# A two-layer graph network on one Trainium2 core: edge tables loaded first, node rows five chunks ahead of edge rows, the first attention gathers one stage earlier

## The chip, the core and the metric

The kernel runs on one core of one Trainium2 chip. The metric is the device time of one execution in microseconds (us). The kernel before took 3258.1 us, the median of three runs (3253.19 to 3259.97).

A core has five engines with their own instruction streams: TensorE (PE, matrix products), VectorE (DVE), ScalarE (ACT), GpSimd (POOL) and SyncE (SP). They meet only through semaphores. Transfers are issued by an engine and carried out by 16 DMA engines. Here SP issues the plain transfers and POOL issues the indirect ones, which gather or scatter 128 rows each by a column of indices.

## The reference, cut to what matters

N = 50000 nodes of 128 features, E = 50000 edges sorted by `dst`.

```python
h = relu(layernorm(x))                          # per node row
xt = h @ W.T + bias                             # W, bias, a_src, a_dst: mixes of 3 slices by coeffs
alpha = leaky_relu(sum(xt[src] * a_src) + sum(xt[dst] * a_dst))   # 4 heads
alpha = softmax of alpha over the edges of one dst
x = x + segment_sum(xt[src] * alpha, dst)       # layer 1: attention
h = relu(layernorm(x))
mask = sigmoid(relu(h[src] @ W1[:128] + h[dst] @ W1[128:] + b1) @ W2 + b2)
agg = sum over the edges of one src of mask * h[dst] / sum of mask
x = x + relu((0.5 * h + 0.5 * agg) @ Wl + bl)   # layer 2 (h alone for nodes without edges)
```

## The kernel before, in words

`program` (L1764) runs parts one after the other. Each is an `nc.Block`: all engines start it together and meet at its end.

1. `constants` (L214): SP loads twelve weight tables (L247), DVE mixes the three slices and PE folds them into `k.proj`. About 0 to 14 us.
2. `edges_in` (L302): SP loads `e.src`, `e.dst` and `prev` (L325). `prev` is `dst` shifted by one edge, so that DVE can compare each edge with the one ahead of it and write into `flag` whether `dst` is unsorted (L337 to L341). Edge p * 392 + t lies in partition p, column t, so the tables have 127 full partitions and one short one.
3. `edges_sorted` (L350): a sort inside an `If` on `flag`. With these inputs it is jumped over. GpSimd's `iota` at L376 stands ahead of the `If`.
4. `edge_marks` (L466): DVE derives tables from `e.dst` and `e.src`, among them `dst_pick` (L497), the indices of the gathers in the next part.
5. `nodes_in` (L547): the stage that this change is mostly about. It goes over chunks of 128 x 10 rows, 40 of them (the last has 80 node rows and 2 edge columns). Chunk c has two halves. The node half loads 1280 rows of `x`, normalizes, transposes and multiplies them and stores `by_src` (660 KB) and `pairs` (1300 KB). The edge half gathers the rows `x[dst]` of ten edge columns (L622, one indirect transfer per column, on POOL), treats them alike and stores `by_dst` (660 KB).
6. `attention` (L815): 28 chunks of 14 edge columns. POOL gathers `by_src` rows (`pick`, L880) and scatters results (`put_rows`, L887). DVE does the scans.
7. `joints`, `messages`, `nodes_out`: the rest. The change doesn't touch them.

In `nodes_in` every engine walks the chunks with `node_chunks` (L109), which hands `body` the chunk `now` and those up to `lead` ahead of it. There are NB = 5 buffers. DVE does `statistics` of chunk c + 2, then `keep` of chunk c (four groups), then `keep_scores` of chunk c (L712). ACT and PE work on the same groups between them. On SP the body for chunk c is

```python
wait_apart(sp, k.sp_past, stored[coming.buf], 48 * coming.turn)    # L597, coming = c + 4
sp.dma_start(pair_rows[...], coming.rows(x, ...))                  # L598
... wait mul_kept; store by_src and pairs                          # L602 to L604
... wait e_kept; store by_dst                                      # L605, L606
```

Chunk c + 4 has the buffers of chunk c - 1, so the wait of L597 is for all three stores of the chunk just before. POOL waits for the same count (L620) before it gathers edge chunk c into the buffers of c - 5.

Of the kernel before, what the change touches and what calls it, by code (L numbers as in the profile page):

```python
# [125 lines left out]

def edge_chunks(eng, body):
# [28 lines left out]
class Const:  # L156


    def __init__(self, m):
# [13 lines left out]
        self.eps = m.sb("eps", [P, 1])  # L173
        self.pool_past = m.sem("pool_past")
# [19 lines left out]

class Edges:
# [18 lines left out]
def constants(nc, m, k, coeffs, lin_weight, lin_bias, att_src, att_dst, w1, b1, w2, b2, wl, bl):  # L214
    w_all = m.sb("w_all", [P, SLICES, D])
    col_all = m.sb("col_all", [P, 3, SLICES])
    mix = m.sb("mix", [P, SLICES])
    w_mix = m.sb("w_mix", [P, D])
    cols = m.sb("cols", [P, 3])
    eye_att = m.sb("eye_att", [P, D + 2 * HEADS])  # L220
    bias_wide = m.sb("bias_wide", [P, P])
    ps_w = m.ps("ps_w")
    ps_b = m.ps("ps_b")
    loaded, filled, drawn, mixed, spread, folded, kept = (
        m.sem("const_loaded"), m.sem("const_filled"), m.sem("const_drawn"), m.sem("const_mixed"),
        m.sem("const_spread"), m.sem("const_folded"), m.sem("const_kept"))

    with nc.Block() as block:
        @block.sync
        def _(sp):  # L230
            loads = [
                (w_all[:, :, :], lin_weight.rearrange("b o i -> o b i")),
                (col_all[:, 0, :], lin_bias.rearrange("b o -> o b")),
                (col_all[:, 1, :], att_src.rearrange("b q h c -> (q h c) b")),
                (col_all[:, 2, :], att_dst.rearrange("b q h c -> (q h c) b")),
                (mix[:, :], coeffs.unsqueeze(0).to_broadcast([P, SLICES])),
# [8 lines left out]
            with nc.allow_non_contiguous_dma(reason="small weights, once"):  # L245
                for to, of in loads:
                    sp.dma_start(to, of).then_inc(loaded, 16)  # L247
            wait_apart(sp, k.sp_past, loaded, 16 * len(loads))
            sp.sem_inc(kept, 1)

        @block.gpsimd
        def _(pool):
            wait_apart(pool, k.pool_past, filled, 1)
            nc.gpsimd.affine_select(out=k.ident[:, :], in_=k.ones[:, :], pattern=[[-1, P]], compare_op=ALU.is_equal,
                                    fill=0.0, base=0, channel_multiplier=1).then_inc(drawn, 1)
            nc.gpsimd.affine_select(out=k.before[:, :], in_=k.ones[:, :], pattern=[[1, P]], compare_op=ALU.is_gt,
                                    fill=0.0, base=0, channel_multiplier=-1).then_inc(drawn, 1)
            nc.gpsimd.affine_select(out=k.upto[:, :], in_=k.ones[:, :], pattern=[[-1, P]], compare_op=ALU.is_ge,
                                    fill=0.0, base=0, channel_multiplier=1).then_inc(drawn, 1)
            nc.gpsimd.iota(k.trash[:, :], pattern=[[0, 1]], base=N, channel_multiplier=1,  # L260
                           allow_small_or_imprecise_dtypes=True).then_inc(drawn, 1)
            wait_apart(pool, k.pool_past, drawn, 4)

        @block.vector
        def _(v):
            v.memset(k.ones[:, :], 1.0).then_inc(filled, 1)
            v.memset(k.eps[:, :], EPS)
            v.memset(eye_att[:, :], 0.0).then_inc(spread, 1)
            v.wait_ge(kept, 1)

            v.tensor_scalar(w_mix[:, :], w_all[:, 0, :], mix[:, 0:1], None, op0=ALU.mult).then_inc(mixed, 1)
            v.tensor_scalar(cols[:, :], col_all[:, :, 0], mix[:, 0:1], None, op0=ALU.mult).then_inc(mixed, 1)
            for b in range(1, SLICES):
                v.wait_ge(mixed, 2 * b)
                v.scalar_tensor_tensor(out=w_mix[:, :], in0=w_all[:, b, :], scalar=mix[:, b:b + 1], in1=w_mix[:, :],
                                       op0=ALU.mult, op1=ALU.add).then_inc(mixed, 1)
                v.scalar_tensor_tensor(out=cols[:, :], in0=col_all[:, :, b], scalar=mix[:, b:b + 1], in1=cols[:, :],
                                       op0=ALU.mult, op1=ALU.add).then_inc(mixed, 1)
            v.wait_ge(mixed, 2 * SLICES)
            v.wait_ge(spread, 1)  # L280
            v.wait_ge(drawn, 1)
            for h in range(HEADS):
                rows = slice(CH * h, CH * h + CH)
                v.tensor_copy(eye_att[rows, D + h:D + h + 1], cols[rows, 1:2])
                v.tensor_copy(eye_att[rows, D + HEADS + h:D + HEADS + h + 1], cols[rows, 2:3])
            v.tensor_copy(eye_att[:, 0:D], k.ident[:, :])
            v.tensor_scalar(bias_wide[:, :], k.ones[:, :], cols[:, 0:1], None, op0=ALU.mult).then_inc(spread, 1)
            v.wait_ge(folded, 2)
            v.tensor_copy(k.proj[:, :], ps_w[:, 0:D + 2 * HEADS])
            v.tensor_copy(k.proj_bias[:, :], ps_b[:, 0:D + 2 * HEADS]).then_inc(kept, 1)  # L290
            v.wait_ge(kept, 2)

        @block.tensor
        def _(pe):
            pe.wait_ge(spread, 2)
            pe.matmul(ps_w[:, 0:D + 2 * HEADS], w_mix[:, :], eye_att[:, :], start=True, stop=True).then_inc(folded, 1)
            pe.matmul(ps_b[:, 0:D + 2 * HEADS], bias_wide[:, :], eye_att[:, :], start=True, stop=True).then_inc(folded, 1)

def edges_in(nc, m, k, e, src, dst, flag):  # L302

    prev = m.sb("prev", [P, T], I32)
# [239 lines left out]

def nodes_in(nc, m, k, e, x, by_src, by_dst, pairs, spent):  # L547

# [1278 lines left out]
```

## Time and profile before

| | us |
|---|---|
| median of three runs | 3258.1 |
| the profiled execution | 3261.86 |
| its span, first to last instruction | 3260.1 |
| first indirect gather of `nodes_in` begins | 49.51 |
| DVE begins in `attention` | 601.00 |
| busy: POOL | 2187.0 (67%) |
| busy: DVE | 1989.1 (61%) |
| busy: PE | 1300.5 (40%) |
| busy: ACT | 1191.6 (37%) |

The busy share is a mean over stages that are limited by different things. A row with an `x` count is a group of instructions. In the timeline the columns are start, busy time, engine, line, operation, and in square brackets how long the engine sat idle before it and what ended that. "SPq" is SP's issue of a transfer. "issue" as a releaser means that the engine waited for nothing that the profile shows. For POOL's gathers that is the time between two issues of descriptors.

### The profile page before, as it was taken

The page shows a single profiled execution, that of the slowest core. Times are in us where ns is not written, and L with a number is a line of the kernel's source. Part 1 is how long each engine was busy: PE and PEld are TensorE (multiplying, and loading weights), DVE is VectorE, ACT ScalarE, POOL GpSimd, SP SyncE. Part 2 cuts the span into 40 slices and gives each one's busy share as a digit, 9 for nine tenths or more (in the row PEclk, how much of TensorE's full clock was granted, in tenths as well). Part 3 has the DMA queues.
Part 4 walks back from the last instruction along what each step waited for, and adds up shares of the span by engine and source line. Part 5 has one row for each costly group of instructions (what it writes and reads, how often), then busy time and mean ns, then how long its engine had stood idle before and what let it go on. Part 6 is the DMA issues. An engine that isn't in the chain of part 4 may idle for free. (4 is left out here: it accounts for less than half of the span.)

```text
span 3260.1 us, 35764 instructions
## 1 busy us (share of the span) xinstructions
PE 1300.5 (40%) x8254; PEld 1185.4 (36%) x8254; DVE 1989.1 (61%) x5877; ACT 1191.6 (37%) x2702; POOL 2187.0 (67%) x1974
## 2 busy tenths in 40 slices
PE   0888788311221112211125343333433434320776
PEld 0788778311121112211114333233332333320555
DVE  3667776577767777777746454444544445430999
ACT  1777777333333333333312212122121221211887
POOL 3767776377777777777646888888888888874000
PEclk9888888655556555655556665666666666655999
DMA  2687888543344434443322333333334444433996
GB/s 75 249 295 296 303 309 305 184 137 127 127 137 138 140 127 135 128 149 126 110 76 53 61 62 63 60 62 62 61 62 68 80 82 77 82 41 70 294 324 204
DMA packets 332371, 451.70 MB, mean 139 GB/s; under 512 B 43004, under 2 KB 272054, under 8 KB 327316
## 3 DMA queue, kind: packets, MB, share of 16 engines
q1 hardware_dynamic: 219220, 313.43, 27.9%
q0 software_dynamic: 113088, 137.57, 21.8%
q8 instruction: 24, 0.39, 0.0%
q14 instruction: 39, 0.32, 0.0%
HBM read 209.39 MB, written 261.01 MB: 144 GB/s over the span
## 5 line engine op out<-in xcount | busy, mean ns | idle before, releaser
L1374 POOL DMA_INDIRECT sums<-me_out,me_to x392 | 635.1, 1620 | 153.4 <-issue 115.0
L887 POOL DMA_INDIRECT node_pairs<-at_out,put_at x392 | 413.0, 1054 | 145.5 <-issue 118.8
L880 POOL DMA_INDIRECT at_src<-by_src,src_at x392 | 373.5, 953 | 157.5 <-issue 109.1
L1367 POOL DMA_INDIRECT me_prod<-node_pairs,me_at x392 | 388.7, 992 | 128.3 <-issue 118.8
L622 POOL DMA_INDIRECT dst_rows<-in_x_dram,in_dst_at x392 | 370.3, 945 | 154.3 <-issue 112.7
L1086 PE MATMUL at_ps_t<-ident,at_h 128*128 128x128 f32 x392 | 102.5, 406 | 831.8 <-ACT at_h L1067 739.3
L1086 PEld LDWEIGHTS at_ps_t<-ident,at_h 128*128 128x128 f32 x392 | 72.2, 212 | 847.8 <-ACT at_h L1067 847.4
L1578 PE MATMUL me_ps_q<-w_dst,me_turned 128*128 128x128 f32 x784 | 142.1, 345 | 378.4 <-DVE me_prod L1497 378.4
L1439 DVE SCALAR_TENSOR_TENSOR me_same<-me_ps_r,me_keys,upto 128x128 f32<-128x128 f32 x392 | 115.4, 348 | 272.3 <-PE me_ps_r L1556 272.2
L1578 PEld LDWEIGHTS me_ps_q<-w_dst,me_turned 128*128 128x128 f32 x784 | 130.7, 255 | 388.6 <-issue 385.1
L1589 PE MATMUL me_ps_v<-me_msg,me_same 128*128 128x130 f32 x784 | 173.8, 354 | 202.9 <-DVE me_msg L1510 202.9
L1589 PEld LDWEIGHTS me_ps_v<-me_msg,me_same 128*128 128x128 f32 x784 | 150.8, 264 | 211.0 <-issue 181.4
L1491 DVE TENSOR_TENSOR me_to<-me_to_f,me_spill 128x14 int32<-128x14 f32 x28 | 4.9, 174 | 343.5 <-DMA sums<-me_out,me_to 343.4
L1710 ACT ACTIVATE no_mixed<-no_x,no_small 128x128 f32<-128x128 f32 x391 | 165.6, 485 | 70.0 <-DVE no_small L1678 70.0
L786 PE MATMUL ps_a<-proj,turned 128*128 128x132 f32 (+1 forms) x782 | 177.1, 313 | 0.0
L1531 ACT ACTIVATE me_turned<-me_ps_t 128x512 f32<-128x512 f32 x112 | 60.9, 544 | 309.8 <-PE me_ps_t L1567 309.5
L787 PE MATMUL ps_b<-w_src,turned 128*128 128x128 f32 (+1 forms) x782 | 172.9, 308 | 0.0
L1537 ACT ACTIVATE me_held<-me_logit,b 128x14 f32<-128x14 f32 x28 | 7.7, 276 | 437.9 <-DVE me_logit L1504 437.9
L737 ACT ACTIVATE src_rows<-pair_rows,small 128x128 f32<-128x128 f32 x391 | 167.0, 490 | 0.6 <-DVE small L673 0.6
L1040 DVE TENSOR_TENSOR at_out<-at_ps_p,b 128x512 f32<-128x512 f32 x112 | 67.4, 623 | 161.7 <-PE at_ps_p L1096 160.1
L1067 ACT ACTIVATE at_h<-at_out,at_small 128x128 f32<-128x128 f32 x392 | 153.8, 480 | 27.1 <-DVE at_small L1018 27.1
L1543 ACT ACTIVATE me_out<-me_ps_v 128x390 f32<-128x390 f32 (+1 forms) x140 | 66.5, 475 | 244.8 <-PE me_ps_v L1591 196.8
(259 smaller groups left out, 4604.9 us busy)
## 6 DMA issues: line engine op xcount, KB each, us to landing
node_pairs<-pair_rows SPq DMA_DIRECT2D x39, 1300.0 KB
at_dst<-by_dst SPq DMA_DIRECT2D x28, 924.0 KB, 6.6
by_src<-src_rows SPq DMA_DIRECT2D x39, 660.0 KB
by_dst<-dst_rows SPq DMA_DIRECT2D x39, 660.0 KB
sums<-zeros SPq DMA_DIRECT2D x28, 910.0 KB, 4.5
no_total<-sums SPq DMA_DIRECT2D x39, 650.0 KB, 7.0
h_rev<-at_h SPq DMA_DIRECT2D x28, 896.0 KB, 3.8
me_h<-h_rev SPq DMA_DIRECT2D x196, 128.0 KB, 2.1
```

The source lines that it names most:

```text
L622: pool.indirect_dma_start(dst_rows[coming.buf][:, j, 0:D], None, x[:, :], bass.IndirectOffsetOnAxis(dst_at[coming.buf][:, j:j + 1], 0)).th ...
L737: act.activation(src_rows[ch.buf][0:p, j, 0:D], pair_rows[ch.buf][0:p, j, 0:D], ACT.Relu, bias=s[0:p, 7, j:j + 1], scale=s[0:p, 6, j:j + 1])
L786: pe.matmul(ps_a[b][0:p, i * XT:(i + 1) * XT], turned[b][:, i, 0:p], k.proj[:, 0:XT], start=True, stop=True)
L787: ins = pe.matmul(ps_b[b][0:p, i * D:(i + 1) * D], turned[b][:, i, 0:p], k.w1_src[:, :], start=True, stop=True)
L880: pool.indirect_dma_start(src_rows[b][:, j, :], None, by_src[:, :], bass.IndirectOffsetOnAxis(src_at[b][:, j:j + 1], 0)).then_inc(picked[b ...
L887: pool.indirect_dma_start(pairs[:, :], bass.IndirectOffsetOnAxis(put_at[b][:, j:j + 1], 0), out_rows[b][:, j, :], None, bounds_check=N - 1 ...
L1086: ins = pe.transpose(ps_t[:, i * P:(i + 1) * P], h_rows[b][:, EC - 1 - (j + i), :], k.ident[:, :])
L1367: pool.indirect_dma_start(prod[b][:, j, :], None, halves[:, :], bass.IndirectOffsetOnAxis(at_in[b][:, j:j + 1], 0)).then_inc(picked[b], 16)
L1374: pool.indirect_dma_start(sums[:, :], bass.IndirectOffsetOnAxis(at_out[b][:, i:i + 1], 0), out[b][:, i, :], None, compute_op=ALU.add).then ...
L1578: ins = pe.matmul(ps_q[g % 2][:, i * D:(i + 1) * D], turned[g % 2][:, i, :], k.w1_dst[:, :], start=True, stop=True)
L1589: ins = pe.matmul(into, same[b][:, j + i, :], msg[:, j + i, :], start=True, stop=not two)
L1710: ins = act.activation(mixed[ch.buf][0:p, j, :], x1[ch.buf][0:p, j, 0:D], ACT.Relu, bias=s[0:p, 5, j:j + 1], scale=s[0:p, 4, j:j + 1])
```

## The change

It has six parts.

- **A. Opening.** `constants` and `edges_in` become one block, `opening`. SP loads the edge tables first, each in 112 + 15 partitions and the short row. `prev` is gone: DVE compares columns of `dst_f` with their left neighbours, and only the last edge of each partition is loaded again, as a column `ahead` (112 + 15 elements). The twelve weight loads are issued from ACT, and nothing in this block waits for them.
- **B.** The `iota` ahead of the sort goes into the `If`.
- **C.** `edge_marks` goes. `dst_pick` is made at the start of `nodes_in`. The other marks are made by DVE in the body whose `soon` is slot 41 (`MARKS_AT`). Mixing and folding the weights is done by DVE and PE at the start of `nodes_in`, after the indices of the first gathers.
- **D.** `nodes_in` walks 45 slots (`lagged_chunks`): slot n has node chunk n and edge chunk n - 5. Five slots at the start have node rows only, five at the end edge rows only.
- **E.** `stored` counts the two node stores (32 a turn), a new `e_stored` the edge store (16). SP's wait ahead of the next `x` load is for `stored`, POOL's wait ahead of a gather for `e_stored`.
- **F.** The first 14 gathers of `attention` are issued by POOL at the end of `nodes_in`, after a wait that all `by_src` and `pairs` rows are stored. `attention` blanks less of `peak`, `total` and `acc`.

The core of the diff:

```diff
+LAG = NB
+def lagged_chunks(eng, body, lead):
+    def at(n):
+        if not 0 <= n <= NCHUNKS + LAG:
+            return None
+        return Slot(n, n % NB, chunk(n), chunk(n - LAG))
...
+def opening(nc, m, k, e, src, dst, flag, coeffs, lin_weight, ...):
+    EVEN = 112
...
+            for to, of in [(e.dst[0:EVEN, :], rows(dst)[0:EVEN, :]),
+                           (e.dst[EVEN:P - 1, :], rows(dst)[EVEN:P - 1, :]),
+                           (e.dst[P - 1:P, 0:REST], dst[LAST_FULL:E].unsqueeze(0))]:
+                sp.dma_start(to, of).then_inc(dst_in, 16)
+                sp.dma_start(ahead[1:EVEN + 1, :], rows(dst)[0:EVEN, T - 1:T]).then_inc(dst_in, 16)
+                sp.dma_start(ahead[EVEN + 1:P, :], rows(dst)[EVEN:P - 1, T - 1:T]).then_inc(dst_in, 16)
...
+            wait_apart(sp, k.sp_past, src_in, 48)
+        @block.scalar
+        def _(act):
...
+                    act.dma_start(to, of).then_inc(k.weights_loaded, 16)
...
-            v.memset(e.src[:, :], 0)
-            v.memset(e.dst[:, :], PAD_DST)
-            v.memset(prev[:, :], 0).then_inc(blank, 1)
-            v.wait_ge(loaded, 16 * 7)
+            v.memset(e.dst[96:P, :], PAD_DST)
+            v.memset(e.src[96:P, :], 0)
...
-            nc.gpsimd.iota(number_i[:, :], pattern=[[1, RADIX]], base=0, channel_multiplier=0).then_inc(numbered, 1)
             with pool.If(pool.value_load(flag[0:1, 0:1], min_val=0, max_val=P) != 0):
+                nc.gpsimd.iota(number_i[:, :], pattern=[[1, RADIX]], base=0, channel_multiplier=0).then_inc(numbered, 1)
...
 # nodes_in, SP
-                    wait_apart(sp, k.sp_past, stored[coming.buf], 48 * coming.turn)
+                if coming and coming.node:
+                    wait_apart(sp, k.sp_past, stored[ch.buf], 32 * ch.turn)
...
+                if now and now.edge:
+                    ch = now.edge
+                    wait_apart(sp, k.sp_past, e_kept, ch.c + 1)
+                    sp.dma_start(by_dst[:, bass.ds(ch.c * NC, columns(ch)), :],
+                                 dst_rows[ch.buf][:, 0:columns(ch), :]).then_inc(e_stored[ch.buf], 16)
-            node_chunks(sp, body, lead=4, buffers=NB)
+            lagged_chunks(sp, body, lead=4)
 # nodes_in, POOL
-                    wait_apart(pool, k.pool_past, stored[coming.buf], 48 * coming.turn)
+                    wait_apart(pool, k.pool_past, e_stored[coming.buf], 16 * coming.turn)
...
+            for h in range(NB):
+                wait_apart(pool, k.pool_past, stored[h], 32 * uses(h, NB))
+            first.pick(pool, k, by_src, 0, 0)
 # nodes_in, DVE
+            v.tensor_scalar(e.dst_pick[:, 0:T], e.dst_f[:, :], float(N - 1), None, op0=ALU.min).then_inc(limited, 1)
+            for b in range(NB):
+                indices(b, b)
+            for b in range(2):
+                first.indices(v, e, b, b)
+            weights()
...
+                if soon and isinstance(soon.n, int) and soon.n == MARKS_AT:
+                    marks()
 # attention, POOL
-            pick(0, 0, 0)
             with pool.Fori(0, ECHUNKS // 2 - 1) as t:
```

The order of instructions on SP (its issues of transfers) for the first chunks of `nodes_in`. Before:

```order
L598 DMA pair_rows<-in_x_dram 128x10x128 x5
L604 DMA by_src<-src_rows 128x1320 [waits in_mul_kept]
L604 DMA node_pairs<-pair_rows 128x2600
L606 DMA by_dst<-dst_rows 128x1320 [waits in_e_kept]
L598 DMA pair_rows<-in_x_dram 128x10x128 [waits in_stored0]
L604 DMA by_src<-src_rows 128x1320 [waits in_mul_kept]
L604 DMA node_pairs<-pair_rows 128x2600
L606 DMA by_dst<-dst_rows 128x1320 [waits in_e_kept]
```

Now, from the same place, with slots 3 and 4 (node rows only) and slot 5 (the first with an edge half):

```order
L595 DMA pair_rows<-in_x_dram 128x10x128 [waits in_stored2]
L601 DMA by_src<-src_rows 128x1320 [waits in_mul_kept]
L601 DMA node_pairs<-pair_rows 128x2600
L595 DMA pair_rows<-in_x_dram 128x10x128 [waits in_stored3]
L601 DMA by_src<-src_rows 128x1320 [waits in_mul_kept]
L601 DMA node_pairs<-pair_rows 128x2600
L595 DMA pair_rows<-in_x_dram 128x10x128 [waits in_stored4]
L601 DMA by_src<-src_rows 128x1320 [waits in_mul_kept]
L601 DMA node_pairs<-pair_rows 128x2600
L605 DMA by_dst<-dst_rows 128x1320 [waits in_e_kept]
```

The `by_dst` store of chunk c has moved from slot c to slot c + 5, and `in_stored` no longer counts it.

On POOL, around the end of `nodes_in`. Before:

```order
L622 DMA dst_rows<-in_x_dram,in_dst_at 128x128 [waits in_stored4,in_indexed]
L622 DMA dst_rows<-in_x_dram,in_dst_at 128x128
L591 UNCONDITIONAL_BRANCH
L875 UNCONDITIONAL_BRANCH [waits barrier_Pool_Activation_PE_DVE_SP_gather]
L880 DMA at_src<-by_src,src_at 128x132 [waits at_indices]
L880 DMA at_src<-by_src,src_at 128x132 x13
```

Now:

```order
L622 DMA dst_rows<-in_x_dram,in_dst_at 128x128 [waits in_e_stored4,in_indexed]
L622 DMA dst_rows<-in_x_dram,in_dst_at 128x128
L266 DMA at_src<-by_src,src_at 128x132 [waits in_stored3,in_stored4,in_stored2,at_indices,in_stored1,in_stored0]
L266 DMA at_src<-by_src,src_at 128x132 x13
L587 UNCONDITIONAL_BRANCH
L975 UNCONDITIONAL_BRANCH [waits barrier_Pool_Activation_PE_DVE_SP_gather]
```

The first fourteen gathers of `attention` stand ahead of the barrier instead of behind it, and behind a wait for the node stores alone.

## Rows read from the trace of the kernel before

**Rows 1.** Window of `nodes_in`: length, busy time of each engine, granted clock, DMA share, GB/s.

```profile
49.00:601.00 552.00, 426.37 (x3131) 413.42 (x3131) 360.87 (x1631) 383.94 (x1140) 370.33 (x392) 0.85 0.78 283
```

**Rows 2.** Timeline of the opening.

```profile
16.04 2.93 SPq L325 DMA_DIRECT2D e_src<-in_src_dram  x2
...
35.41 0.36 DVE L334 CAST e_dst_f<-e_dst 128x392 f32<-128x392 int32 x1 [19.40 <-DMA prev<-in_dst_dram]
...
40.07 0.06 DVE L486 MEMSET first<- 128x1 f32 x1 [2.40 <-PEq L373]
...
49.51 1.17 POOL L622 DMA_INDIRECT dst_rows<-in_x_dram,in_dst_at  x1 [10.87 <-DVE in_dst_at L631]
```

**Rows 3.** DMA of the first 60 us: GB/s in 40 slices of 1.5 us; one issue.

```profile
GB/s 0 131 4 103 73 86 1 0 0 0 0 14 17 25 25 25 24 24 48 122 24 24 25 4 0 0 5 0 0 0 0 0 0 0 84 298 311 297 291 293
...
col_all<-in_L_gnn_att_dst_dram SPq DMA_DIRECT2D x1, 1.5 KB, 2.3
```

**Rows 4.** Waits of SP, 100 to 550 us: total, times, longest.

```profile
SPq L80 <- DMA by_dst<-dst_rows: 259.0, 28, 10.7
...
SPq L604 <- DVE pair_rows L686: 5.5, 2, 3.2
```

**Rows 5.** Timeline of SP over one chunk.

```profile
521.33 0.57 SPq L598 DMA_DIRECT2D pair_rows<-in_x_dram  x1
...
523.59 1.51 SPq L606 DMA_DIRECT2D by_dst<-dst_rows  x1
533.86 0.57 SPq L598 DMA_DIRECT2D pair_rows<-in_x_dram  x1
```

**Rows 6.** Windows of two microseconds inside that chunk.

```profile
521.00:523.00 2.00, 2.00 (x19) 1.86 (x18) 0.89 (x6) 2.00 (x7) 0.94 (x1) 1.00 0.23 58
...
529.00:531.00 2.00, 2.00 (x16) 2.00 (x16) 1.04 (x2) 0.66 (x2) 1.39 (x3) 0.75 0.99 410
```

**Rows 7.** POOL's gathers of `nodes_in` and their waits, whole run.

```profile
L622 POOL DMA_INDIRECT dst_rows<-in_x_dram,in_dst_at x392: 938/945/1165, 49.5 to 562.3; - x196
  issue: 112.7, 365
  DMA by_dst<-dst_rows: 30.4, 25
```

**Rows 8.** DVE's end of one chunk and its next wait for a gather.

```profile
494.97 2.02 DVE L523 BATCH_NORM_STATS2 stats<-pair_rows 128x6 f32<-128x128 f32 x10
...
505.18 0.20 DVE L698 TENSOR_TENSOR dst_rows<-e_scores,proj_bias 128x40 f32<-128x40 f32 x1
...
509.33 2.03 DVE L640 BATCH_NORM_STATS2 stats<-dst_rows 128x6 f32<-128x128 f32 x10 [2.01 <-DMA dst_rows<-in_x_dram,in_dst_at]
...
518.95 0.20 DVE L698 TENSOR_TENSOR dst_rows<-e_scores,proj_bias 128x40 f32<-128x40 f32 x1
```

**Rows 9.** The start of the stage: first statistics, first stores.

```profile
55.93 2.03 DVE L523 BATCH_NORM_STATS2 stats<-pair_rows 128x6 f32<-128x128 f32 x10 [6.67 <-DMA pair_rows<-in_x_dram]
...
99.47 0.40 SPq L604 DMA_DIRECT2D by_src<-src_rows  x1
```

**Rows 10.** The end of the stage on DVE.

```profile
592.02 0.17 DVE L698 TENSOR_TENSOR dst_rows<-e_scores,proj_bias 128x8 f32<-128x8 f32 x1
...
601.00 0.25 DVE L931 COPY src_at<-e_src 128x14 int32<-128x14 int32 x2 [8.81 <-PEq L591]
```

**Rows 11.** The start of `attention`: DVE and POOL.

```profile
604.02 1.57 DVE L944 MEMSET zeros<- 128x1820 f32 x1 [0.33 <-issue]
...
620.42 0.25 DVE L964 TENSOR_TENSOR score<-at_src,at_dst 128x56 f32<-128x56 f32 x1 [14.08 <-DMA at_src<-by_src,src_at]
...
651.03 1.03 POOL L887 DMA_INDIRECT node_pairs<-at_out,put_at  x1 [13.38 <-DVE at_out L1040]
```

**Rows 12.** Issues of `at_dst`, page, part 6: KB each, us to landing.

```profile
at_dst<-by_dst SPq DMA_DIRECT2D x28, 924.0 KB, 6.6
```

**Rows 13.** Waits of POOL, 600 to 1600 us.

```profile
POOL node_pairs L887 <- DVE at_out L1040: 13.4, 1, 13.4
```

More of the change, by code:

```diff
@@ new lines, in body @@
+                if now and now.node:
+                    ch = now.node
+                    part = (slice(0, ch.parts), slice(0, ch.tiles))
+                    wait_apart(sp, k.sp_past, mul_kept, ch.c * NGROUPS + ch.groups())
+                    for table, rows, width in ((by_src, src_rows, XT), (pairs, pair_rows, PAIR)):
+                        sp.dma_start(ch.rows(table, slice(0, width)), rows[ch.buf][part]).then_inc(stored[ch.buf], 16)
+                if now and now.edge:
[3 more added lines that the diff above has]
+                                 dst_rows[ch.buf][:, 0:columns(ch), :]).then_inc(e_stored[ch.buf], 16)
@@ new lines, in norm @@
+            def norm(slot, g):
+                node, edge, s = slot.node, slot.edge, small[slot.buf]
+                if node and g < node.groups():
+                    p = node.parts
+                    q, b, j0, n = node.group(g)
+                    for j in range(j0, j0 + n):
+                        ins = act.activation(src_rows[node.buf][0:p, j, 0:D], pair_rows[node.buf][0:p, j, 0:D], ACT.Relu,
+                                             bias=s[0:p, 7, j:j + 1], scale=s[0:p, 6, j:j + 1])
+                    ins.then_inc(norm_done, 1)
+                if edge and g < edge.groups():
+                    j0, n = edge_group(edge, g)
+                    for j in range(j0, j0 + n):
+                        ins = act.activation(centred[edge.buf][:, j, :], dst_rows[edge.buf][:, j, 0:D], ACT.Relu,
+                                             bias=s[:, 8, NC + j:NC + j + 1])
+                    ins.then_inc(e_norm_done, 1)
@@ new lines, in multiply @@
+            def multiply(slot, g):
+                node, edge = slot.node, slot.edge
+                if node and g < node.groups():
+                    p = node.parts
+                    q, b, j, n = node.group(g)
+                    pe.wait_ge(turn_kept, q + 1)
+                    wait_past(pe, mul_kept, q - 1)
+                    for i in range(n):
+                        pe.matmul(ps_a[b][0:p, i * XT:(i + 1) * XT], turned[b][:, i, 0:p], k.proj[:, 0:XT], start=True, stop=True)
+                        ins = pe.matmul(ps_b[b][0:p, i * D:(i + 1) * D], turned[b][:, i, 0:p], k.w1_src[:, :], start=True, stop=True)
+                    ins.then_inc(mul_done, 1)
+                if edge and g < edge.groups():
+                    q, b, _, _ = edge.group(g)
+                    j, n = edge_group(edge, g)
+                    pe.wait_ge(e_turn_kept, q + 1)
+                    if g == 0:
+                        wait_past(pe, e_read, edge.c)
+                    for i in range(n):
+                        ins = pe.matmul(ps_s[:, (j + i) * HEADS:(j + i + 1) * HEADS], e_turned[b][:, i, :],
+                                        k.proj[:, XT:XT + HEADS], start=True, stop=True)
+                    ins.then_inc(e_mul_done, 1)
@@ L824, in attention @@
     assert NT % 2 == 0
-    src_rows = [m.sb(f"at_src{i}", [P, EC, XT]) for i in range(2)]
+    src_rows, picked, ready = first.rows, first.picked, first.ready
     dst_rows = [m.sb(f"at_dst{i}", [P, EC, XD]) for i in range(2)]
```

517 lines of the change are left out of this document (259 added, 258 removed).

## The prediction

> **What bounds the kernel now.** I read the windows by stage first, then for the two stages that the change touches the waits of each engine, and last the timeline at the places where one stage hands over to the next.
>
> The opening takes 49.5 us in which almost nothing flows. DVE waits 19.4 us for the edge tables [rows 2], and the slices of 1.5 us show why: the tables trickle in at 24 or 25 GB/s, while the weights before them came at up to 131 [rows 3]. A table of 127 rows of 1568 bytes (199 KB) takes 7.8 us at that pace, and `src` and `dst` come one behind the other.
>
> `nodes_in` takes 551.5 us from the first gather at 49.51 to DVE's start in `attention` at 601.00 [rows 2, 10]. No engine fills it: PE is busy 426 of 552, POOL 370, DVE 361, and DMA has a share of 0.78 [rows 1]. What paces it is SP. In 450 us SP waited 28 times for the stores of the chunk just before, 9.25 us each, and only 5.5 us for DVE [rows 4]. A chunk reads so: `x` load at 521.33, the three stores until 523.59 + 1.51, then nothing until all three have landed and the next load goes at 533.86 [rows 5]. So DMA runs at 410 GB/s in one part of a chunk and at 58 in another [rows 6]. DVE had finished the chunk at 519.15, 4.4 us before SP issued its last store [rows 8, 5].
>
> POOL stands right beside that bound. A gather takes 0.945 us and 0.309 us to the next [rows 7], 1.25 together, 12.5 for a chunk of ten. From 49.5 to 562.3 there are 391 steps; at 1.25 they need 490 us, so 23 us are lost, and the 30.4 us of waits for `by_dst` stores hold these. The mean chunk is 512.8 / 39.1 = 13.1 us. DVE in turn waits for gathers, 2.0 us at 509.33; a chunk in which it doesn't wait takes it 505.30 - 494.97 = 10.3 us [rows 8] (it starts the next chunk right after the 505.18 row).
>
> In `attention` POOL waits once for DVE, 13.4 us, and from 651.03 on it issues without a gap [rows 11, 13]. So whatever brings that first scatter forward brings the end forward, and the parts behind it are the same code.
>
> **Part by part.** The sum is made against the profiled execution, 3261.86 us (span 3260.1). That is 3.8 us above the median of 3258.1.
>
> *A, B, C, opening.* The blanking is done at about 1.9 us instead of 16.0 (0.9 us of smaller memsets after a start at 0.9). Five issues for `dst` and `ahead` at 0.5 us follow, and the last is the 15-element one. A transfer of 4-byte elements landed 2.3 us after its issue [rows 3], so DVE goes on at about 6.8. The check of the order took 35.41 to 37.67, and from there to DVE's first row behind the sort 2.40 [rows 2]; both stay, so DVE is in `nodes_in` at 11.5. One min over 392 columns, one index copy and POOL's start take about 1.2: the first gather is at 12.7 instead of 49.5, a gain of 36.8. I take 36.5. Loads of 112 rows are not in this trace. The lower bound is that they trickle as those of 127 do: two tables of 7.8 us, a gain of 21. The upper bound is 38, since the issues and the check remain. The weights' mixing is 5 us of DVE work that lies between the first gather and the landing of the first `x` rows, which took 6.4 us [rows 2, 9]; without that cover it would cost at most those 5. The twelve issues on ACT, the `iota` and the `src` loads lie beside DVE's wait and check; I cost them at nothing, 1 us if `src` lands behind the check. The 8 us of marks are put beside edge slots in which DVE waits for gathers; if it doesn't wait there, they cost 8.
>
> How many engines serve a load decides the lower bound. The trace has the 127-row loads at 24 to 25 GB/s, and 128-row loads at 131. The Trainium skill, page "DMA: Bandwidth & Descriptors", section "Why a DMA increments its semaphore by 16 and not by 1", says that such a transfer is split over the largest number of engines up to 16 that divides its partitions: one for 127, sixteen for 112, fifteen for 15. By that rule the split costs nothing and the gain is the 36.5; if it were wrong for 112, the gain would be 21.
>
> *D, E, the stage.* Three terms: POOL's start, its pace, the drain.
>
> Start: POOL fills the five buffers in 62.5 us. Then it needs the `by_dst` store of edge chunk 0, which is now in slot 5. Slot 0 starts 6.4 us after the first gather; three statistics of about 4 us and four groups of about 2 make its store 20 us later (bound: 43.5 before, with the gathers' waits in it [rows 9]). Slots with node rows only queue 2.6 of the 3.26 MB, so I scale SP's wait of 9.25 to 7.5 and add 1.7 of issues: 9.2 a slot. The stores of slot 5 go at 6.4 + 20 + 5 x 9.2 = 72.4 and land 10 later, at 82.5. POOL idles 20 us. Bounds: 0, and 39 if each of the five slots takes a full 13.
>
> Pace: SP now waits only for the node stores, which are queued ahead of `by_dst`, so about 2 us less, and DVE is not what it waits for. The 0.65 MB left in flight still flows: 3.9 MB a chunk with the gathers is 9.6 us at the 410 GB/s of rows 6. SP's loop falls to about 11, DVE needs 10.3, and POOL's 12.5 is the slowest. The gap of 4.4 us between DVE's end and SP's last store is what covers POOL's 23 us of waits. What is late next is POOL itself. So 342 gathers take 427.5 us, and POOL issues the last one at 62.5 + 20 + 427.5 = 510 after its first, instead of 513.7. Bound above: the chunk stays at 13.1, 34 x 0.6 = 20 us more.
>
> Drain: before, 563.2 to 601.0, 37.8 us for the stores of four chunks [rows 7, 10]. Now node rows are long stored, and three edge-only slots are left. DVE's edge half is about half of 10.3, so 5 a slot, 15, with 2 for the gather's landing, 4 for the last store's, 1 for the barrier: 22. Bounds 18.5 (POOL's fourteen new gathers take 17.5) and 38. The wait ahead of these gathers has nothing behind it but them, and the node stores landed some slots before.
>
> Stage: 510 + 22 = 532 against 551.5, a gain of 19.5.
>
> *F, attention.* From DVE's start to the first scatter 50.0 us [rows 11]. Now set-up is 4.6 - 1.7 = 2.9 (the rows to 605.59, less a smaller memset of `acc` and the index copies), then `at_dst` has to come, 6.6 us [rows 12], instead of the gathers until 620.42. From there to the scatter 30.6 stay. 40.1 against 50.0, a gain of 10. Bounds: 7 (a stream half as slow again) and 14 (one that lands in 2.3, as the small transfer of rows 3).
>
> Sum: 36.5 + 19.5 + 10 = 66. 3261.86 - 66 = 3195.9 profiled, and 3258.1 - 66 = 3192 as a median.
>
> **Rivals.**
> 1. *The pace doesn't move* (3209). SP's wait for the node stores ends little earlier, since `by_dst` of the slot before shares the engines, or POOL's loop over five buffers stays as long. For it: the 3.26 MB still pass one queue. Against: the 58 GB/s windows [rows 6]. 17 us lost: 3209.
> 2. *112-row loads trickle too* (3207). 15 us lost.
> 3. *Better than forecast* (3175). The node-only slots run at 7 us and three groups overlap more than I count, so that POOL idles 8 us, and the drain hides under the fourteen gathers (18.5): 15 to 17 us won.
> 4. *Slower than before* (3277). Every slot costs its 13 us whatever is in it, because the chain statistics, normalizing, transposing, storing sets it. Then 45 slots stand for 40: five more are 65 us, against 36.5 + 10 won elsewhere, so +18.5 and 3277. It decides where the ten half slots average over 13 - (65 - 46.5) / 10 = 11.2 us. For it: PE's busy share of 0.77 at a granted clock of 0.85 [rows 1]. Against: the last chunks of before, without gathers, already ran faster than 13 (37.8 us for four), and a half slot has half of DVE's and ACT's rows.
>
> **How the numbers follow.** Chances: forecast 0.52, rival 1 0.18, rival 2 0.05, rival 3 0.20, rival 4 0.05. The forecast's own range is 3182 to 3202. For 8 in 10 the range takes in rivals 1, 2 and 3 with some slack for their terms: 3168 to 3218. A measurement of this kernel tells 0.2%, 6.5 us, from no change. All cases but rival 4 are faster by more: faster 0.95, same 0.02, slower 0.03 (rival 4 with fewer slots at full length ends inside 0.2% or on the fast side).
>
> **What would show it.** The first gather near 13 us, with DVE waiting 5 us and not 20 for the edge tables. One idle stretch of POOL of about 20 us after fifty gathers, and hardly any wait for `by_dst` later; SP waiting for DVE's `mul_kept` or `e_kept` more than for stores. POOL's last gather of the stage near 523, `attention` near 545, its first scatter 40 us later, and POOL without a wait behind it. It is wrong if POOL's chunks stay near 13 us, if the slots at either end take 11 or more, or if the first gather comes after 25.

## The result, and the profile after

The changed kernel takes 3219.35 us (median of four runs, 3216.8 to 3220.24), the kernel before 3256.5 (four runs, 3253.19 to 3259.97). The ratio is 0.9885, with a 95% interval of 0.9869 to 0.9900. So the change brings 37 us, and 66 were forecast. The profiled execution has a span of 3218.3, against 3260.1: there the change brings 41.8, since the profiled execution of the kernel before, 3261.86, lies above that kernel's median.

The opening, the timeline of DVE and of POOL's first gather, answers to [rows 2]:

```profile
6.68 0.15 DVE L364 CAST ahead_f<-ahead 128x1 f32<-128x1 int32 x1 [4.56 <-DMA ahead<-in_dst_dram]
...
12.11 1.16 POOL L622 DMA_INDIRECT dst_rows<-in_x_dram,in_dst_at  x1 [9.04 <-DVE in_dst_at L696]
```

DVE waits 4.56 us for the tables instead of 19.40, and the first gather starts at 12.11 instead of 49.51: 37.4 us.

`nodes_in`, the windows of the whole stage, of its node-only slots, of its middle and of its end; columns as in [rows 1]:

```profile
12.00:566.80 554.80, 424.41 (x3135) 410.21 (x3135) 375.51 (x1715) 385.31 (x1144) 388.41 (x406) 0.83 0.81 284
34.00:78.00 44.00, 32.58 (x249) 30.76 (x249) 37.03 (x168) 30.96 (x89) 31.28 (x33) 0.92 0.80 279
100.00:450.00 350.00, 281.30 (x2108) 273.33 (x2109) 239.81 (x1074) 257.79 (x768) 260.10 (x273) 0.84 0.89 311
520.00:540.00 20.00, 8.72 (x42) 8.54 (x42) 13.69 (x59) 6.80 (x23) 15.28 (x16) 0.50 0.29 89
```

The stage is no shorter: 554.8 us against 551.5 from the first gather to DVE in `attention`. DMA's share in 100 to 450 us rose to 0.89, and the rate only to 311 GB/s. The same window of the kernel before:

```profile
100.00:450.00 350.00, 289.47 (x2135) 280.76 (x2134) 245.21 (x1100) 260.01 (x774) 250.31 (x266) 0.84 0.82 301
```

POOL's gathers in the groups by line, POOL's wait for the stores up to 600 us (both [rows 7]), and where the longest ends in the timeline:

```profile
L622 POOL DMA_INDIRECT dst_rows<-in_x_dram,in_dst_at x392: 948/955/1202, 12.1 to 540.9; - x196
```

```profile
POOL dst_rows L622 <- DMA by_dst<-dst_rows: 41.0, 18, 26.6
```

```profile
101.61 0.95 POOL L622 DMA_INDIRECT dst_rows<-in_x_dram,in_dst_at  x1 [26.57 <-DMA by_dst<-dst_rows]
```

Of 41.0 us of waits 26.6 are one: POOL has filled five buffers by 75.03, and the first `by_dst` store goes only in slot 5. The other 17 hold 14.4 us. SP's waits in 100 to 550 us [rows 4], and its timeline in the node-only slots and in slot 5:

```profile
SPq L80 <- DMA node_pairs<-pair_rows: 137.7, 25, 6.9
SPq L80 <- DVE pair_rows L756: 100.6, 25, 10.2
```

```profile
43.52 0.78 SPq L601 DMA_DIRECT2D by_src<-src_rows  x1
...
54.85 0.83 SPq L601 DMA_DIRECT2D by_src<-src_rows  x1
...
67.03 0.76 SPq L601 DMA_DIRECT2D by_src<-src_rows  x1
...
89.18 0.77 SPq L601 DMA_DIRECT2D by_src<-src_rows  x1
89.99 0.43 SPq L601 DMA_DIRECT2D node_pairs<-pair_rows  x1
90.47 1.39 SPq L605 DMA_DIRECT2D by_dst<-dst_rows  x1
```

SP's 259 us of waits for `by_dst` became 138 us for the node stores and 101 for DVE. Slots 1 to 5 are (89.18 - 43.52) / 4 = 11.4 us apart, not 9.2. SP's waits for the node stores in 34 to 101 us, and DVE's timeline over the same slots:

```profile
SPq L595 <- DMA node_pairs<-pair_rows: 53.0, 6, 10.3
```

```profile
41.36 2.02 DVE L502 BATCH_NORM_STATS2 stats<-pair_rows 128x6 f32<-128x128 f32 x10
...
48.78 2.03 DVE L502 BATCH_NORM_STATS2 stats<-pair_rows 128x6 f32<-128x128 f32 x10 [0.22 <-DMA pair_rows<-in_x_dram]
50.73 2.02 DVE L707 BATCH_NORM_STATS2 stats<-dst_rows 128x6 f32<-128x128 f32 x10
```

SP waits about 9.6 us in each of them and issues for 1.8. DVE alone is faster: with node rows only it takes 7.4 us for a slot (41.36 to 48.78). But its statistics run two slots ahead, so from 50.73 on, in slot 3, it already works on edge rows. On DVE only the first three slots hold node rows alone. Full slots (the loads of `x` from 109.43 to 469.25, 28 slots) take 12.85, against 13.1.

The end of the stage and the start of `attention`, timelines of DVE and of POOL [rows 10, 11]. The POOL rows are the last of the fourteen early gathers, the next gather, and the first scatter:

```profile
547.36 0.20 DVE L764 TENSOR_TENSOR e_scores<-ps_s,small 128x40 f32<-128x40 f32 x1 [2.59 <-PE ps_s L896]
...
554.05 0.20 DVE L764 TENSOR_TENSOR e_scores<-ps_s,small 128x40 f32<-128x40 f32 x1 [3.30 <-PE ps_s L896]
...
560.53 0.20 DVE L764 TENSOR_TENSOR e_scores<-ps_s,small 128x40 f32<-128x40 f32 x1 [6.05 <-PE ps_s L896]
...
562.11 0.17 DVE L768 TENSOR_TENSOR dst_rows<-e_scores,proj_bias 128x8 f32<-128x8 f32 x1
566.88 0.06 DVE L1026 MEMSET reset_in<- 128x4 f32 x1 [4.61 <-PEq L587]
...
575.86 0.26 DVE L1054 TENSOR_TENSOR score<-at_src,at_dst 128x56 f32<-128x56 f32 x1 [5.58 <-DMA at_dst<-by_dst]
```

```profile
558.51 0.95 POOL L266 DMA_INDIRECT at_src<-by_src,src_at  x1 [0.30 <-issue]
567.72 0.95 POOL L266 DMA_INDIRECT at_src<-by_src,src_at  x1 [8.26 <-issue]
...
606.51 1.02 POOL L984 DMA_INDIRECT node_pairs<-at_out,put_at  x1 [21.48 <-DVE at_out L1130]
```

Edge-only slots take 6.5 us, with DVE waiting for PE at a granted clock of 0.50. They aren't what ends the stage. POOL is done with its early gathers at 559.46, and DVE starts in `attention` 7.42 us later; the experiments below find the same distance each time. From DVE's start to the first scatter it takes 39.6 us instead of 50.0. That scatter comes 44.5 us earlier than before. POOL's wait ahead of it is 21.48 us and not 13.38, since its fourteen gathers are done earlier; behind it comes no wait that the kernel before hasn't. The spans keep 41.8 of the 44.5: the gathers of `attention` are busy for 375.6 us instead of 373.5, and 0.6 I can't place.

### The profile page after: what moved, and what is told of

Read it like the earlier page. It is cut to its first block and busy times, and to the rows that moved or that the text cites. A ratio compares the mean times of both kernels' runs of the same rounds, so it can differ in the third digit from the quotient of the medians.

```text
span 3218.3 us, 36026 instructions
## 1 busy us (share of the span) xinstructions
PE 1293.9 (40%) x8254; PEld 1177.8 (37%) x8254; DVE 1988.2 (62%) x5921; ACT 1193.5 (37%) x2707; POOL 2193.8 (68%) x1973
## 3 DMA queue, kind: packets, MB, share of 16 engines
q1 hardware_dynamic: 216542, 312.63, 28.4%
q0 software_dynamic: 113088, 137.57, 21.8%
## 5 line engine op out<-in xcount | busy, mean ns | idle before, releaser
L266 POOL DMA_INDIRECT at_src<-by_src,src_at x392 | 375.6, 958 | 127.4 <-issue 119.8
L1150 ACT ACTIVATE at_small<-at_small,eps 128x14 f32<-128x14 f32 x28 | 8.6, 306 | 399.0 <-DVE at_small L1099 399.0
```

Of the source, the lines that this page charges most:

```text
L266: pool.indirect_dma_start(self.rows[b][:, j, :], None, by_src[:, :], bass.IndirectOffsetOnAxis(self.at[b][:, j:j + 1], 0)).then_inc(self.p ...
```

## The experiments

After the result the theory was this. The saved drain (the time from POOL's last gather of the stage to DVE's start in `attention`) is paid back at POOL's start, because edge chunk 0 is stored only in slot 5. And the pace doesn't reach POOL's 12.5 us, because the transfer engines sustain 311 GB/s for this mix, not the 410 that I took from a window of two microseconds. The rival for the second part is the order of waits: SP's round trip ahead of each load of `x`. Each median is of 4 to 11 runs, and each ratio is to the kernel before on the same chip. The changed kernel wasn't run again beside the experiments. Differences from its 3219.35 are therefore between chips, on which the kernel before has medians from 3256.5 to 3259.8. They are good to some 4 us.

**e1 and e2: edge rows 0 and 2 slots behind.** With a lag that isn't a multiple of five the edge half has other buffers than the node half. With lag 0 the marks are made in slot 39 instead of 41.

```diff
-LAG = NB
+LAG = 0          # e1; e2: 2, e5: 3, e11: 4
...
-        return Slot(n, i % NB, Chunk(...), Chunk(n - LAG, i % NB, k + (i // NB - 1)))
+        return Slot(n, i % NB, Chunk(...), Chunk(n - LAG, (i - LAG) % NB, k + (i - LAG) // NB))
```

> The changed kernel with node and edge rows of one chunk in one slot again (LAG = 0, 40 slots); opening, split semaphores and early gathers stay. Theory A (the lag only moves POOL's idle time: 26.6 us at the start in exchange for a shorter drain): POOL has no idle stretch after fifty gathers, its last gather of the stage comes about 25 us earlier (near 516), the drain grows from 25 to about 38, and since the last node rows are stored only at the end the fourteen early gathers are no longer hidden (+15): about 3221, the same within 5 us as the changed kernel (3219). Theory B (the stage is bound by bytes at about 310 GB/s, whatever the order): the last gather comes no earlier than 541 minus 5, and the time is 3219 + 13 + 15 = 3247. Theory C (the lag itself is worth what was forecast for the stage and something else ate it): slower than 3240 with the last gather after 541.

> The changed kernel with a lag of two slots instead of five (42 slots, edge halves use the buffer of their own chunk). Theory A (POOL idles because edge chunk 0 is stored only in slot 5): with slot 2 the store lands before POOL has filled its five buffers, so the idle stretch of 26.6 us falls to 0 to 5, the last gather comes at about 518, the drain is some 10 us longer because the last node stores hold up the early gathers: about 3207. Theory B (bytes): no earlier than the changed kernel, 3219 or more.

Lag 0: 3236.45 (ratio 0.9934, 0.9920 to 0.9949), lag 2: 3215.03 (0.9874, 0.9858 to 0.9890). POOL's waits up to 700 us, lag 0, then lag 2:

```profile
POOL at_src L266 <- DMA node_pairs<-pair_rows: 43.4, 1, 43.4
...
POOL dst_rows L622 <- DMA by_dst<-dst_rows: 18.9, 16, 4.0
```

```profile
POOL at_src L266 <- DMA node_pairs<-pair_rows: 23.0, 1, 23.0
...
POOL dst_rows L622 <- DMA by_dst<-dst_rows: 7.3, 13, 1.0
```

The start idle goes, as the theory has it. With lag 0 the last gather comes at 517.6, and the forecast of 516 holds. With lag 2 it is 508.1, ten earlier than expected. But both medians miss, by 15 and 8 us. The first gathers of `attention` wait until all node rows are stored, and the nearer the edge rows are to the node rows, the longer POOL stands there: 43.4 and 23.0 us. I had priced that too low. Lag 5 hides this wait entirely.

**e3: `x` loaded three slots ahead, not four.** SP's wait is then for stores issued a slot earlier.

```diff
-            def body(now, _1, _2, _3, coming):
+            def body(now, _1, _2, coming):
...
-            lagged_chunks(sp, body, lead=4)
+            lagged_chunks(sp, body, lead=3)
```

> The changed kernel with SP loading x three slots ahead instead of four, so that its wait ahead of the load is for the stores of two slots back. Theory A': the node-only slots last 11.3 us because SP issues one slot's stores only when the last one's have landed; with two in flight they take 8, POOL's idle stretch falls from 26.6 to about 10, and with shorter queues for e_kept some of POOL's 14 us of later waits go too: 3219 - 16 - 5 = 3198. Theory B (bytes at 310 GB/s): slots 0 to 4 take 2.66 + 0.6 MB / 0.31 = 10.5 us each, idle stretch 22, time 3215.

3214.19 (0.9856, 0.9841 to 0.9871). The window of its middle, SP's longest wait in 100 to 450 us, and POOL's for the stores up to 700:

```profile
100.00:450.00 350.00, 293.96 (x2178) 286.07 (x2176) 246.27 (x1107) 265.14 (x790) 256.09 (x270) 0.84 0.92 309
```

```profile
SPq L80 <- DVE pair_rows L756: 222.7, 24, 12.9
```

```profile
POOL dst_rows L622 <- DMA by_dst<-dst_rows: 38.3, 18, 21.8
```

This is what bytes at 310 GB/s would give (a start idle of 22, 3215 us), not two gains of 16 and 5. SP waits for no store any more, and yet the rate is 309 GB/s and the start idle 21.8. But the edit does a second thing: each load of `x` goes a slot later too. DVE waits for rows of `x` now, 26.4 us in 90 to 470 us, and in the first slots:

```profile
46.14 2.03 DVE L502 BATCH_NORM_STATS2 stats<-pair_rows 128x6 f32<-128x128 f32 x10 [5.26 <-DMA pair_rows<-in_x_dram]
```

So one wait took the place of the other. That SP's round trip costs nothing in a slot isn't shown by it; what is shown is that loading three ahead gains about 5 us (9 by the ratios), and that in the profiled execution 4.8 of them are in the start idle.

**e4: E undone.** SP waits for `by_dst` again ahead of the load.

```diff
                     wait_apart(sp, k.sp_past, stored[ch.buf], 32 * ch.turn)
+                    if coming.edge:
+                        wait_apart(sp, k.sp_past, e_stored[coming.edge.buf], 16 * coming.edge.turn)
```

> The changed kernel with SP waiting for the edge store of the slot before as well, as the kernel before did. Theory A' (SP's wait paced the full slots before, POOL paces them now): the full slots go from 12.7 back to 13.1, 34 x 0.35 = 12 us slower, 3231. If POOL's ring of five buffers paced them all along, and the wait was only beside it: 3219 to 3222.

3230.55 (0.9916, 0.9904 to 0.9929), as expected: the separate count is worth 11 us, 10 by the ratios. The middle falls back to what the kernel before shows:

```profile
100.00:450.00 350.00, 288.21 (x2107) 280.60 (x2106) 242.01 (x1083) 257.38 (x765) 252.40 (x266) 0.83 0.82 303
```

**e5 and e6: lag 3, alone and with `x` three ahead.** e6 is both edits.

> The changed kernel with a lag of three slots. Theory A (edge chunk 0's store must land before POOL has filled its five buffers, about 62.5 us after its first gather): at 11.2 us a node-only slot, slot 3 lands at about 78, so POOL idles 3 to 5 us at the start instead of 26.6 and its last gather comes near 513 (541 with a lag of five, 508 with two). POOL's wait for the last node stores ahead of the early gathers is between 0 (lag five) and 23 us (lag two), about 10. Sum: attention begins near 550, 3219 - 16 = 3203. If the lag does nothing by this way, 3215 to 3219 as with two.

> Lag three and SP's loads three slots ahead together. If the two gains are apart (POOL's start; SP's one slot in flight), both add up: 3203 - 5 = 3198. If DMA at a share of 0.9 is what is left, the second brings nothing on top: 3203 or a little more.

Lag 3: 3204.58 (0.9830, 0.9817 to 0.9844; runs from 3201.16 to 3211.71). Both kernels are beaten, the changed one by 15 us (18 by the ratios). e6: 3206.23 (0.9846, 0.9833 to 0.9860), no different, so the two gains don't add up. POOL's waits with lag 3:

```profile
POOL dst_rows L622 <- DMA by_dst<-dst_rows: 22.4, 20, 6.1
...
POOL at_src L266 <- DMA node_pairs<-pair_rows: 11.2, 1, 11.2
```

With lag 3 both waits are short: 6.1 us is the longest at the start, and 11.2 at the end.

**e7: F undone.** The fourteen gathers are issued at the start of `attention` again.

```diff
-            for h in range(NB):
-                wait_apart(pool, k.pool_past, stored[h], 32 * uses(h, NB))
-            first.pick(pool, k, by_src, 0, 0)
 # attention, POOL
+            pick(0, 0)
```

> The changed kernel with the first fourteen gathers of attention back behind the barrier. By the term for F, the stage ends no earlier (its drain and not POOL's fourteen gathers ends last), and from the barrier to the first scatter it takes 49 to 50 us instead of 39.6: 3219 + 10 = 3229. If the early gathers lengthened the drain, their undoing costs less: 3224 or less.

3228.47 (0.9904, 0.9889 to 0.9920). DVE starts in `attention` at 560.32, and the first scatter comes 50.35 us later instead of 39.6. DVE's first score:

```profile
580.04 0.26 DVE L1052 TENSOR_TENSOR score<-at_src,at_dst 128x56 f32<-128x56 f32 x1 [16.31 <-DMA at_src<-by_src,src_at]
```

The wait is for the gathers again, 16.31 us. What F gives can be counted in the traces: 50.35 - 39.63 = 10.7 us from DVE's start to the scatter. It takes back 1.5 us, since the stage ends 23.5 us after its last gather here and 25.0 with F. Together 9.2, and the medians differ by 9.1 (6 by the ratios). The two profiled executions can't be compared directly: in this one the last gather of the stage comes 5 us earlier, which the edit can't cause, and behind the first scatter 5.8 us more pass, which I can't place.

**e8: tables of 127 rows loaded in one piece.**

```diff
-            for to, of in [(e.dst[0:EVEN, :], rows(dst)[0:EVEN, :]),
-                           (e.dst[EVEN:P - 1, :], rows(dst)[EVEN:P - 1, :]),
+            for to, of in [(e.dst[0:P - 1, :], rows(dst)),
```

> The changed kernel with dst, the column of last edges and src each loaded in one piece of 127 partitions instead of 112 and 15. If 127 partitions go through one DMA engine at 25 GB/s, dst lands 8 us after its issue, src 8 us behind it (the opening waits for both), and the first gather comes at 24 to 28 us instead of 12.1: 3219 + 14 = 3233. If the 25 GB/s of before were due to the three tables together and not to 127 rows, the first gather comes at 13 to 15: 3220.

3230.68 (0.9911, 0.9896 to 0.9926). DVE's wait for the tables, in the timeline:

```profile
15.47 0.15 DVE L361 CAST ahead_f<-ahead 128x1 f32<-128x1 int32 x1 [13.34 <-DMA ahead<-in_dst_dram]
```

It is 13.34 us instead of 4.56, and the first gather starts at 27.69 instead of 12.11. So 15.6 us of the opening's 37.4 come from the split at row 112. Between the profiled executions all of it comes through (spans of 3233.9 and 3218.3), between the medians 11.

**e9: 0.68 MB more stored in each slot with node rows.**

```diff
-for table, rows, width in ((by_src, src_rows, XT), (pairs, pair_rows, PAIR)):
+for table, rows, width in ((by_src, src_rows, XT), (k.spare, src_rows, XT), (pairs, pair_rows, PAIR)):
```

> The changed kernel with one transfer more in each slot that has node rows: src_rows is stored a second time, into a table that nobody reads (660 KB a slot, 26 MB in all), and `stored` counts it. Theory B, bytes: with gathers a full slot moves 3.93 MB in 12.74 us, 308 GB/s, and the transfer engines have little left (share 0.89). Then 0.66 MB more are 2.1 us a slot at 311 GB/s: full slots of 14.9 us, node-only slots 13.2 instead of 11.3, 38 slots of 2.1 and one short, about 3219 + 80 = 3300 (3285 to 3315), GB/s in 100:450 still 305 to 320, share 0.9 or more. Theory A, the order of waits (SP's round trips, POOL's buffers): the store costs SP an issue of 0.5 us and rides in windows that run below the peak; slots grow by 0.5 to 1 us, about 3240 (3235 to 3255), and GB/s rises to 350 or more.

3257.64 (0.9994, 0.9985 to 1.0003): 38 us above the changed kernel (36 by the ratios), which neither theory has. The window of the middle, and the plain queue in the list of DMA queues (packets, MB, share of 16 engines' span) of this kernel, and then that of the changed one:

```profile
100.00:450.00 350.00, 271.97 (x1988) 264.61 (x1986) 223.47 (x1003) 241.11 (x717) 231.86 (x244) 0.81 0.92 336
```

```profile
q1 hardware_dynamic: 222254, 339.03, 30.0%
```

```profile
q1 hardware_dynamic: 216542, 312.63, 28.4%
```

So 311 GB/s is no ceiling in bytes: with one plain store more, 336 flow. What the added store takes is engine time, by which I mean the share of the 16 engines times the length: 0.300 x 3257.0 - 0.284 x 3218.3 = 63 us for 26.4 MB, 418 GB/s at full share. A full slot of the changed kernel moves 3.99 MB in 0.89 x 12.85 = 11.4 us of engine time, 350 GB/s at full share. Slots grew from 12.85 to 13.89 us (28 loads of `x`, 123.05 to 511.96), by 1.04, while about 1.4 us of engine time were added to each (0.92 x 13.89 - 11.4 = 1.4). The start idle grew too, from 26.6 to 38.1. So most of the added transfer time comes through, although the engines' share was only 0.89.

Two things keep this from being a clean test. `stored` counts the added store, so SP's round trip grows with it. And busy time isn't a fixed price for bytes. e3 has the same plain transfers as the changed kernel:

```profile
q1 hardware_dynamic: 216542, 312.63, 29.1%
```

That is 936 us of engine time against 914. Differences of 20 us in engine time can come from the overlap alone.

**e10: the kernel before, with `x` three ahead.** The edit of e3.

> The kernel before, with one edit: SP loads the x rows three chunks ahead instead of four, so that its wait ahead of the load is for stores that were issued a whole chunk earlier. If SP's wait for the stores of the chunk just before paced the stage, as my prediction read it from 28 waits of 9.25 us: those waits go, the chunk falls from 13.1 us towards POOL's 12.5, 39 x 0.6 = up to 23 us, 3235 to 3245. If bytes pace it: only what the share of 0.82 leaves to 0.9, and DVE waits for x rows instead; SP then waits for DVE. 3250 to 3260, 301 GB/s in 100:450 rises to 310 at most. I expect the second, 3253.

3253.47 (0.9982, 0.9972 to 0.9991), as expected. The middle, and POOL's gathers:

```profile
100.00:450.00 350.00, 291.11 (x2156) 282.10 (x2156) 245.31 (x1102) 262.11 (x780) 257.31 (x273) 0.84 0.91 309
```

```profile
L622 POOL DMA_INDIRECT dst_rows<-in_x_dram,in_dst_at x392: 941/947/1168, 49.5 to 549.6; - x196
```

The 28 waits of 9.25 us are gone, the share rises from 0.82 to 0.91, and the chunk falls from 13.1 to 500.1 / 39.1 = 12.8 us, no further. DVE waits for `x` in its place, as in e3 (100 to 450 us):

```profile
DVE stats L523 <- DMA pair_rows<-in_x_dram: 28.1, 13, 3.4
```

So taking SP's wait away, with the loads a chunk later, gives 0.3 us of the 0.6 that a chunk was longer than POOL's 12.5.

**e11: lag 4.**

> The changed kernel with edge rows four slots behind node rows instead of five (44 slots). The start idle of POOL after its fifty gathers falls from 26.6 us by one node-only slot (11.3) to about 15; the wait of POOL for node stores ahead of the first attention gathers is nil at five and 11 at three, so at most 3 here. One edge-only slot of 6.5 us goes from the end. If the time is what POOL waits plus the drain, it falls by 8 to 11: 3209 (3205 to 3214), between 3219 and 3204.6. If lag three was best only by the spread of its runs, four is no different from five: 3217 or more.

3214.13 (0.9854, 0.9839 to 0.9869), at the upper edge of the 3205 to 3214 that were expected. The start idle is 15.6 as forecast, but the other waits for `by_dst` hold 20.3 us instead of 14.4: half of what the start gives is taken back on the way. POOL's waits and marks by lag (us, profiled executions, and the medians):

| lag | waits for `by_dst` | wait for node stores | last gather | early gathers issued | DVE in `attention` | median |
|---|---|---|---|---|---|---|
| 5 (the change) | 41.0 | 0 | 540.9 | 559.46 | 566.88 | 3219.4 |
| 4 | 35.9 | 0 | 535.4 | 554.08 | 561.50 | 3214.1 |
| 3 | 22.4 | 11.2 | 520.4 | 550.10 | 557.52 | 3204.6 |
| 2 | 7.3 | 23.0 | 508.1 | 549.53 | 556.95 | 3215.0 |
| 0 | 18.9 | 43.4 | 517.6 | 579.24 | 586.66 | 3236.5 |

In every row DVE starts 7.42 us after POOL is through with the early gathers. It is the same 7.42 in e3, e4, e6, e8 and e9, while the distance from DVE's own last scores to its start runs from 2.75 us (e8, e9) to 32.6 (lag 0). So wherever F is in place, the stage ends with POOL: its last gather, the wait for the node stores, 17.6 us for the early gathers and their first gap, and 7.42. What fills the 7.42 no run shows.

The profiled execution of lag 3, with a span of 3210.0, lies at the slow end of that kernel's runs, and that of lag 2, 3208.4, at the fast end of its own. So the traces can't say where the 10 us between these two medians lie. By POOL's waits alone lag 2 (30.3) would be no worse than lag 3 (33.6).

## Why the prediction was right or wrong

**The opening** was right: 37.4 us against 36.5, with DVE waiting 4.6 where 5 were forecast. e8 shows the bound: unsplit loads lose 15.6 us, the 15 that rival 2 had. So 112 rows don't trickle, and 127 do. By the rule that the prediction cites from the Trainium skill (page "DMA: Bandwidth & Descriptors", section "Why a DMA increments its semaphore by 16 and not by 1"), the trace agrees.

**F** was right: from DVE's start to the first scatter 39.6 us against 40.1, a saving of 10.4. The prediction held that nothing but the early gathers stands behind their wait. That was wrong by 1.5 us at lag 5 (e7), and by far more at lags 0 and 2: the end of the stage hangs on them.

**The stage** was wrong: 554.8 us against 532, a miss of 22.8 in three places. The prediction counted from the first gather to the end of the last, and from there to DVE's start; so does this list.

- *Start, 6.6 us.* The idle stretch of POOL was forecast at 20 and is 26.6. The step that failed is "so I scale SP's wait of 9.25 to 7.5". SP waits 9.6 us in these slots, although two stores are queued and not three, and with 1.8 of issues a slot takes 11.4. Slots 0 to 5 took 54.9 us instead of 46; slot 0's store, 4 us earlier than forecast, made up for a part. With 0.68 MB more a slot grows by 1.7 us in e9, to (98.82 - 46.48) / 4 = 13.1. Without the wait, in e3, the slots still take (87.18 - 40.91) / 4 = 11.6, since DVE waits for `x` there and has edge rows from slot 3 on. A run that takes away the one without bringing the other is missing.
- *Pace, 13.1 us.* "3.9 MB a chunk with the gathers is 9.6 us at the 410 GB/s of rows 6" is the step that failed, and with it that POOL would wait hardly at all. Two microseconds of a good mix were taken for what the whole slot can have; over whole slots it is 311 GB/s. POOL stands 14.4 us in 17 waits, where none were forecast. They replace 17 gaps of 0.3 us, and the gathers themselves are 0.955 us instead of 0.945, which makes 3.9 over 391; together 14.4 - 5.1 + 3.9 = 13.2. That the transfers' time makes these waits is argued from the share of 0.89 and from e9, not shown.
- *Drain, 3.0 us.* 25.0 from the last gather's end instead of 22. The forecast went by DVE: three slots of 5. Its bound of 18.5 for POOL's early gathers, "POOL's fourteen new gathers take 17.5", is the step that failed. It left out what passes between the last of them and the next stage: 17.6 + 7.4 = 25.0. DVE's own way was also longer than forecast, with slots of 6.5 us behind PE at half clock. It ended at 562.28 and would have let `attention` start near 565.0 (e7 has 2.7 us from there to DVE's start), 1.9 us ahead of POOL.

Seen against the kernel before, the drain shrank by 12.7 us (from the last gather's start 38.7 to 26.0), the waits along the way by 16.0 (30.4 to 14.4), the start idle costs 26.6 and the longer gathers 3.9: +1.8, with the 3.3 measured. So the lag of five didn't shorten the stage. What it gave at the end, it took at the start. Beside F it is worth something all the same: with lag 0 and F the kernel is 17 us slower (e1), since the early gathers then wait for the node rows. That edge chunk 0 is stored five slots later was in the prediction, with its cost; that POOL would wait 7 us less in all with a lag of three (33.6 against 41.0) was not.

**Which rival.** Rival 1 (the pace doesn't move) is the nearest: it gave 3209. Its cause, `by_dst` and the rest sharing the engines, fits the traces, but the pace did move by 0.25 us a slot, and e4 shows that E was worth 11 us. Rivals 2 and 4 are out: the tables don't trickle, and edge-only slots take 6.5 us, not 13. Of rival 3, DVE did run a node-only slot in 7.4 us, but SP's stores were 11.4 apart. No rival took a longer start idle and a slower pace together, and these two are 19.7 of the 22.8. The rest of the way from 66 to 37 is 2.7 us that `attention` and what follows take longer, and the 4.6 between the medians and the profiled executions; the opening and F gave 1.3 more than forecast.

**What bounds the stage** was half wrong too. The prediction named SP as the pace and POOL beside it. Ten gathers with their gaps, without any wait, take POOL 12.5 us in the kernel before and in e10, and 12.6 in the changed kernel. That is nearly the whole slot, 13.1, 12.8 and 12.85. So POOL's issuing is the bound, and SP's wait and the transfers only decide over the last 0.25 to 0.6 us. E won 0.25 of them, and loading three ahead 0.3 (e10). Which of the two holds the rest stays open.

## What to carry to other kernels

Work out what a queue can carry from a window that spans whole periods, not from its best two microseconds. A busy share times a length isn't a fixed price for bytes: the same 312.63 MB were 914 us of it in one kernel and 936 in another. When one half of a pipeline is delayed against the other, write down who fills which buffers until the first release: the delay takes idle time at the start as surely as it saves some at the end. Here a lag of three was the best of five by the medians; that the balance of the two waits makes it so isn't shown. When an early gather is put behind a wait for all stores, it ties the end of that other half to the stage, so both have to be sized together, up to the start of the next stage and not only to the last gather.

## What was unexpected in the hardware

- Share and rate part. In the middle of the stage a share of 0.82 goes with 301 GB/s (303 in e4), 0.89 with 311, 0.93 with 312 (e6): the engines are busier and hardly move more. With one more plain store it is 336 at 0.92.
- From the end of the last early gather to DVE's start in `attention` it is 7.42 us in all ten kernels that have early gathers. From DVE's last scores to its start it is 2.7 us in e7, which has none. No run here shows why.
- Gathers of `nodes_in` take 945 ns in the kernel before, 947 in e10, 952 in most experiments and 955 in the changed kernel and e7. No run here shows why.
- PE's granted clock falls from 1.00 to 0.50 (from 2.4 to 1.2 GHz) where PE runs out of work at the end of the stage. It stays there to the end of the stage, also in 550 to 560 us, where PE is busy for 9.41 of 10 us:

```profile
510.00:515.00 5.00, 2.27 (x22) 2.18 (x20) 0.20 (x1) 1.76 (x6) 3.82 (x4) 1.00 0.91 348
515.00:520.00 5.00, 0.00 (x0) 0.00 (x0) 1.12 (x6) 0.00 (x0) 3.81 (x4) 0.50 0.80 294
```
